# A mixture-of-experts stage on one core: router halves transposed and added on VectorE, combine weights turned and spread half a block of products later

## The chip, the core and the metric

The kernel runs on one core of a Trainium2 chip. TensorE (PE) multiplies matrices and transposes, VectorE (DVE) and ScalarE (ACT) work element by element, GpSimd (POOL) does small element work and issues the indirect gathers, SyncE (SP) issues the plain DMAs. The engines run side by side and meet at semaphores. The metric is the device time of one execution in microseconds (us), given as the median of several runs.

## The reference

The reference computes, over 10,000 nodes of width 768, two graph-attention layers (added to x) and then a mixture-of-experts feed-forward, which is the stage that is changed here:

```
xf = layernorm(x)                         # (10000, 768)
router_logits = xf @ gate_w               # 8 experts
scores = softmax(router_logits)
topk_w, topk_idx = top_k(scores, 2)
topk_w = topk_w / sum(topk_w)
combine = einsum("nk,nke->ne", topk_w, one_hot(topk_idx, 8))
h = gelu(einsum("nd,edh->enh", xf, w1) + b1)      # 48 hidden columns per expert
y = einsum("enh,ehd->end", h, w2) + b2
x = x + einsum("ne,end->nd", combine, y)
```

## The kernel before

Five stages follow one another: the edges are ordered, layer 1 and layer 2 of the graph attention run over the edges, the expert weights are prepared, and `moe_ffn` runs over all nodes. `moe_ffn` is the only function that the diff touches.

`moe_ffn` works in 20 groups of 512 nodes (4 tiles of 128). Float32 products are made from a rounded high part and a low remainder, so each product is three matmuls. The eight experts' 48 hidden columns stand side by side: 384 hidden columns in 3 chunks of 128.

For one group g, PE runs this body (the order of its queue is the order of the code):

- `hidden(g, w, m, part)`: the products of hidden chunk m, each chunk in two halves (parts 0 and 1) of nine matmuls of 512 columns, into the PSUM tile `H` (shown as `f_p_h`, L1706).
- `sums(g)`: the router's logits came out as 16 rows by 512 nodes (eight for the high part of the gate weights, eight for the low part). ACT copies them to `lg16`. For each tile one float32 matmul with a constant selection matrix `sel` turns 16 rows by 128 nodes into 128 nodes by 8 experts, which transposes and adds both halves at once (L1687). DVE copies the result (L1572) and goes on to the best two experts and the combine weights: `best_two` and `combine`, which end with the tile `cpad` (L1604).
- `weights_turn(g)`: four transposes of `cpad` (L1694), which wait for DVE; ACT copies the result to `ct` (L1485).
- `weights_spread(g)`: one matmul that spreads the weights over the hidden columns (L1699). DVE then scales the hidden chunks with them (L1609), ACT rounds the high parts (L1496), DVE takes the low parts (L1613), and `unit` multiplies them by the second weights.
- `turn(g+1, h)`: the normalised input of the next group is transposed in eight turns, h = 0 to 7, of three transposes each (L1670), into two PSUM tiles in alternation. ACT takes the high part out of such a tile (`high`, L1471), DVE the low part (`low`, L1558). Turn h waits until the low part of turn h - 2 is out, since it overwrites the same tile.
- `unit(g, u)`: the eight output pieces (L1716 is the bias product, L1722 the rest), added to the input by DVE (L1621) and stored by SP.
- `router(g+1)`: the logits of the next group (L1678, L1680).

The line in `turn` that matters for the order is this:

```python
wait(pe, lo_out, 8 * G + h - 1)
```

DVE's queue holds `best_two`, `combine`, the layer norm's moments of the next group (L1549), two scalings, a low part of the hidden, then low part 0 of the next group's turns, and so on. ACT's queue holds, after `weights_copy`, one normalisation, the second GELU, the high part of hidden chunk 0, and then high part 0 of the next turns. POOL adds the gathered rows to x (L1445) and computes the layer norm's scale. Before the first group POOL also fills the constants (L1411 to L1423) and only then starts the gathers of the first group (L1433).

Of the kernel before, what the change touches and what calls it, by code (L numbers as in the profile page):

```python
# [21 lines left out]
ALU = mybir.AluOpType  # L22
# [7 lines left out]
P = 128  # L30
# [6 lines left out]
TG = GE // P  # L37
# [4 lines left out]
EXPERTS, HID = 8, 48  # L42
# [18 lines left out]
def carried_wait(eng, passed, sem, value):  # L61

    eng.wait_ge(sem, value)
    eng.sem_inc(passed, 1)
# [1237 lines left out]
def moe_ffn(nc, a, d, s, out):  # L1302
# [3 lines left out]
    with ExitStack() as ctx:  # L1306
# [13 lines left out]
        b1 = k.sb("b1", [P, FC])  # L1320
        graw = k.sb("graw", [P, KC, EXPERTS])
        gate = k.sb("gate", [P, KC, 2, EXPERTS], F32R)
        sel = k.sb("sel", [2 * EXPERTS, EXPERTS])
        b2raw = k.sb("b2raw", [96, D])
        b2s = k.sb("b2s", [96, D], F32R)
        spread_f = k.sb("spread_f", [96, P])
# [1 line left out]
        cpad = k.sb("cpad", [P, TG, 96])  # L1328
        ct = k.sb("ct", [96, GE], F32R)
        lg16 = k.sb("lg16", [2 * EXPERTS, GE])  # L1330
        lg = k.sb("lg", [P, TG, EXPERTS])
        top = k.sb("top", [P, TG, 8])
        top_i = k.sb("top_i", [P, TG, 8], mybir.dt.uint32)
# [11 lines left out]
        ROW = [k.ps(f"p_row{i}") for i in range(3)]  # L1345
        raw_in, st = k.sems("s_raw", TG), k.sems("s_st", TG)
        x_in = [k.sems(f"s_x{w}_", TG) for w in range(2)]
        (passed_p, passed_v, staged, init, added, stat, mvr, vv, pw, ln, normed, turned, hi_out, lo_out, router_done, lg16_out,
         sums_done, dv, gap_done, tanh_done, comb_done, ct_done, ct_out, ce_done, h_done, gelu_done, scaled, hhi, hlo,
         unit_done, row_out, small_in, consts) = [  # L1350
            k.sem("s_" + n) for n in ("passed_p", "passed_v", "staged", "init", "added", "stat", "mvr", "vv", "pw", "ln", "normed", "turned",
                                      "hi", "lo", "router", "lg16", "sums", "dv", "gap", "tanh", "comb", "ct", "ct_out",
                                      "ce", "h", "gelu", "scaled", "hhi", "hlo", "unit", "row", "small", "consts")]
        block = k.block()
# [54 lines left out]
        @block.gpsimd  # L1409
        def _(pool):  # L1410
            pool.memset(b2raw[:], 0.0)  # L1411
            pool.memset(spread_f[:], 0.0)
            for n, v in enumerate((-0.5, EPS, -1.0)):
                pool.memset(ln_const[:, 2 * n:2 * n + 2], v)
            pool.memset(cpad[:], 0.0)
            pool.iota(iota_i[:], [[1, EXPERTS]], base=0, channel_multiplier=0)
            pool.memset(sel[:], 0.0).then_inc(consts, 1)
            pool.wait_ge(consts, 1)
            pool.affine_select(out=sel[:], in_=sel[:], compare_op=ALU.not_equal, fill=1.0, base=0,
                               pattern=[[-1, EXPERTS]], channel_multiplier=1).then_inc(init, 1)  # L1420
            pool.wait_ge(init, 1)
            pool.affine_select(out=sel[:], in_=sel[:], compare_op=ALU.not_equal, fill=1.0, base=-EXPERTS,
                               pattern=[[-1, EXPERTS]], channel_multiplier=1).then_inc(init, 1)  # L1423

            def group(G, W):
                wait(pool, ln, 2 * G)
                pool.tensor_copy(stage[:, W, :], s["pnode"][:, bass.ds(TG * G, TG)]).then_inc(staged, 1)

                def gather(tiles):
                    for t in tiles:  # L1430
                        wait(pool, turned, 8 * G - 8 + 2 * t + 2)
                        carried_wait(pool, passed_p, staged, G + 1)
                        pool.indirect_dma_start(raw[:, t, :], None, d["layer2"],  # L1433
                                                bass.IndirectOffsetOnAxis(ap=stage[:, W, t:t + 1], axis=0)).then_inc(raw_in[t], 16)

                start = isinstance(G, int) and G == 0
                gather(range(TG))
                for u in range(2):
                    r = 2 * G + u
                    for t in (2 * u, 2 * u + 1):  # L1440
                        if start:
                            continue
                        pool.wait_ge(raw_in[t], 16 * G + 16)
                        pool.wait_ge(x_in[W][t], 8 * (G - W) + 16)
                        pool.tensor_tensor(x1[:, W, t, :], x1[:, W, t, :], raw[:, t, :], ALU.add).then_inc(added, 1)  # L1445
                    pool.wait_ge(mvr, r + 1)
                    pool.tensor_tensor(rstd[:, u, :], mv[:, u, :, 1], ln_const[:, 2:4], ALU.add)
                    pool.tensor_tensor(nmr[:, u, :], mv[:, u, :, 0], ln_const[:, 4:6], ALU.mult).then_inc(vv, 1)
                    pool.wait_ge(vv, r + 1)
                    pool.tensor_tensor(rstd[:, u, :], rstd[:, u, :], ln_const[:, 0:2], ALU.pow).then_inc(pw, 1)  # L1450
                    pool.wait_ge(pw, r + 1)
                    pool.tensor_tensor(nmr[:, u, :], nmr[:, u, :], rstd[:, u, :], ALU.mult).then_inc(ln, 1)  # L1452

            group(0, 0)
            group(1, 1)
            with pool.Fori(1, NG // 2) as i:
                group(2 * i, 0)
                group(2 * i + 1, 1)
# [78 lines left out]
        def _(dve):  # L1537
# [20 lines left out]
                dve.tensor_tensor(v[:, 1], T[h % 2][:, 0:3 * P].rearrange("p (k j) -> p k j", k=3), v[:, 0].bitcast(F32),  # L1558
                                  ALU.subtract).then_inc(lo_out, 1)

            DV = 8

            def best_two(g):
                n = [DV * g]

                def step(ins):
                    n[0] = n[0] + 1
                    ins.then_inc(dv, 1)
                    dve.wait_ge(dv, n[0])

                dve.wait_ge(sums_done, g + 1)
                step(dve.tensor_copy(lg[:], R[:, 0:TG * EXPERTS].rearrange("p (t e) -> p t e", e=EXPERTS)))  # L1572
                dve.sem_inc(passed_v, 1)
                for t in range(TG):
                    ins = dve.max(top[:, t, :], lg[:, t, :])  # L1575
                step(ins)
                dve.tensor_tensor(gap[:], top[:, :, 0], top[:, :, 1], ALU.subtract).then_inc(gap_done, 1)  # L1577
                for t in range(TG):
                    ins = dve.max_index(top_i[:, t, :], top[:, t, :], lg[:, t, :])  # L1579
                step(ins)  # L1580
                step(dve.tensor_copy(top_f[:], top_i[:, :, 0:2]))  # L1581
                for j in range(2):
                    ins = dve.tensor_tensor(onehot[:, j, :, :], iota_f[:].unsqueeze(1).broadcast_to([P, TG, EXPERTS]),
                                            top_f[:, :, j:j + 1].broadcast_to([P, TG, EXPERTS]), ALU.is_equal)
                step(ins)

            def combine(g):
                n = [DV * g + 5]

                def step(ins):  # L1590
                    n[0] = n[0] + 1
                    ins.then_inc(dv, 1)
                    dve.wait_ge(dv, n[0])

                dve.wait_ge(tanh_done, g + 1)
                dve.tensor_scalar(wgt[:, 0, :], gap[:], 0.5, 0.5, ALU.mult, ALU.add)
                step(dve.tensor_scalar(wgt[:, 1, :], gap[:], -0.5, 0.5, ALU.mult, ALU.add))
                step(dve.tensor_tensor(onehot[:], onehot[:], wgt[:].unsqueeze(3).broadcast_to([P, 2, TG, EXPERTS]), ALU.mult))  # L1598
                step(dve.tensor_tensor(comb[:], onehot[:, 0], onehot[:, 1], ALU.add))
                dve.tensor_copy(comb_hi[:], comb[:]).then_inc(comb_done, 1)  # L1600
                dve.wait_ge(comb_done, 3 * g + 1)
                dve.tensor_copy(cpad[:, :, 0:2 * 32].rearrange("p t (n e) -> p t n e", n=2)[:, :, :, 0:EXPERTS],
                                comb_hi[:].bitcast(F32).unsqueeze(2).broadcast_to([P, TG, 2, EXPERTS])).then_inc(comb_done, 1)
                dve.tensor_tensor(cpad[:, :, 64:64 + EXPERTS], comb[:], comb_hi[:].bitcast(F32), ALU.subtract).then_inc(comb_done, 1)  # L1604
# [59 lines left out]
        def _(pe):  # L1664
# [17 lines left out]
                mm.then_inc(router_done, 1)  # L1682

            def sums(g):
                pe.wait_ge(lg16_out, g + 1)
                for t in range(TG):
                    mm = pe.matmul(R[:, t * EXPERTS:(t + 1) * EXPERTS], lg16[:, t * P:(t + 1) * P], sel[:],  # L1687
                                   start=True, stop=True, skip_group_check=True)
                mm.then_inc(sums_done, 1)

            def weights_turn(g):
# [35 lines left out]
            for h in range(8):  # L1727
                turn(0, h)
            pe.wait_ge(consts, 3)
            pe.wait_ge(init, 2)  # L1730
            router(0, 0)

            def body(g, w, first, last):
                hidden(g, w, 0, 0)
                sums(g)
                hidden(g, w, 0, 1)
                hidden(g, w, 1, 0)
                weights_turn(g)
                hidden(g, w, 1, 1)
                weights_spread(g)  # L1740
                hidden(g, w, 2, 0)
                if not last:
                    turn(g + 1, 0)
                hidden(g, w, 2, 1)
                if not last:
                    turn(g + 1, 1)
                    turn(g + 1, 2)
                for u in range(3):
                    unit(g, u, range(0, FC - 1))
                for u in range(8):  # L1750
# [53 lines left out]
```

## Time and profile before

| What | us |
|---|---|
| median of three runs | 1890.95 |
| lowest and highest run | 1887.07, 1891.32 |
| the profiled execution | 1895.49 |
| span of its instructions | 1893.8 |
| the expert stage: from its first input load (L1374) to the end | 1169.6 to 1893.8 |
| first sums (L1687) of the first and of the last group | 1207.62, 1864.20 |

In the page, PE is busy for 1579.6 us of the span (83%), DVE for 1187.4 (63%), POOL for 765.6 (40%) and ACT for 649.7 (34%); the granted clock is 0.897 of full speed on average, and 1.00 in the expert stage from 1205.5 us on. In a timeline, a row gives the start, the time from the first start to the last end of a run of like instructions, the engine, the line, what was written from what, how many, and in brackets how long the engine had been idle before and for whom. A matmul's end is modelled, so that a run's time overlaps the next row's start: where a run is unbroken, the starts count.

### The profile page before, as it was taken

To read this page: it belongs to the slowest core of one execution; us is meant where nothing else is said; L and a number is where in the kernel's file an instruction comes from. 1 tells how busy PE (TensorE), PEld (TensorE's weight loads), DVE (VectorE), ACT (ScalarE), POOL (GpSimd) and SP (SyncE) were. 2 spreads that over 40 slices of the span, in tenths; PEclk is the share of its full clock that TensorE was granted. 3 is DMA by queue.
4 is the path that set the end of the run, shared out by engine and by line. 5 is a ranking of instruction groups with operands and counts; after the bars stand their busy time and mean duration, and the time that the engine had idled before them with its cause. 6 is when DMAs were issued, how large, how long until landed. Compare 5 with 4: busy or idle time off the path is not lost. (4 is left out here: it accounts for less than half of the span.)

```text
span 1893.8 us, 26600 instructions
## 1 busy us (share of the span) xinstructions
PE 1579.6 (83%) x8558; PEld 1331.1 (70%) x8558; DVE 1187.4 (63%) x2468; ACT 649.7 (34%) x1077; POOL 765.6 (40%) x949
## 2 busy tenths in 40 slices
PE   1423789988889889229999996799999999999999
PEld 1312467767667677219999996588888888888888
DVE  7973677667777675165757562556656566565563
ACT  1023344545444453123222220423334334233241
POOL 2425666655556521334332301443343443433430
PEclk7556789988899988659999998799999999999999
DMA  9003224433344311563232313252443433534431
GB/s 189 1 2 81 75 76 96 95 79 64 84 87 95 82 39 38 91 115 101 81 112 83 117 58 130 68 182 100 138 161 108 159 132 116 183 100 131 169 101 67
DMA packets 115394, 188.55 MB, mean 100 GB/s; under 512 B 42306, under 2 KB 73282, under 8 KB 115204
## 3 DMA queue, kind: packets, MB, share of 16 engines
q1 hardware_dynamic: 95492, 109.03, 19.0%
q0 software_dynamic: 19840, 78.75, 16.7%
q8 instruction: 33, 0.54, 0.1%
q14 instruction: 29, 0.24, 0.1%
HBM read 124.66 MB, written 63.06 MB: 99 GB/s over the span
## 5 line engine op out<-in xcount | busy, mean ns | idle before, releaser
L866 PE MATMUL a_p_h<-a_xt,w1s 128*128 128x512 f32 x1080 | 287.0, 414 | 0.0
L1722 PE MATMUL f_p_row<-w1s,f_hs 128*128 128x384 f32 x1440 | 286.9, 338 | 0.0
L1276 PE MATMUL b_p_row<-b_w2s,b_xt 128*128 128x384 f32 x1440 | 275.6, 349 | 0.0
L1706 PE MATMUL f_p_h<-f_xt,w1s 128*128 128x512 f32 x1080 | 269.2, 397 | 0.0
L1276 PEld LDWEIGHTS b_p_row<-b_w2s,b_xt 128*128 128x128 f32 x1440 | 259.2, 193 | 0.4
L1722 PEld LDWEIGHTS f_p_row<-w1s,f_hs 128*128 128x128 f32 x1440 | 252.6, 188 | 0.0
L866 PEld LDWEIGHTS a_p_h<-a_xt,w1s 128*128 128x128 f32 x1080 | 206.3, 198 | 42.1
L1706 PEld LDWEIGHTS f_p_h<-f_xt,w1s 128*128 128x128 f32 x1080 | 198.5, 188 | 42.7
L1433 POOL DMA_INDIRECT f_raw<-layer,f_stage x80 | 77.6, 970 | 234.0 <-PE f_p_t L1670 231.5
L1558 DVE TENSOR_TENSOR f_xt<-f_p_t,f_xt 128x384 fp32r<-128x384 f32 x160 | 88.6, 554 | 111.6 <-ACT f_xt L1471 111.3
L1445 POOL TENSOR_TENSOR f_x<-f_x,f_raw 128x768 f32<-128x768 f32 x76 | 138.6, 1834 | 22.1 <-DMA f_x<-in_x_dram 22.0
L564 POOL TENSOR_TENSOR a_g<-a_neg_part,a_pos_part 128x512 f32<-128x512 f32 x60 | 78.0, 1300 | 165.2 <-ACT a_neg_part L697 164.8
L1621 DVE TENSOR_TENSOR f_res<-f_p_row,f_x 128x384 f32<-128x384 f32 x160 | 88.2, 552 | 56.0 <-PE f_p_row L1722 56.0
L1471 ACT ACTIVATE f_xt<-f_p_t 128x384 fp32r<-128x384 f32 x160 | 78.3, 489 | 121.0 <-PE f_p_t L1670 120.4
L539 POOL DMA_INDIRECT a_raw<-in_x_dram,a_stage x80 | 90.6, 1132 | 67.7 <-POOL a_stage L537 64.9
L1093 ACT ACTIVATE b_xt<-b_agg 128x512 fp32r<-128x512 f32 x60 | 37.9, 632 | 206.7 <-DVE b_agg L1181 206.7
L1670 PE MATMUL f_p_t<-ident,f_raw 128*128 128x128 f32 x480 | 77.9, 281 | 27.4 <-ACT f_raw L1465 27.4
L656 ACT ACTIVATE a_raw<-a_raw,a_nmr,a_rstd 128x768 f32<-128x768 f32 x80 | 77.5, 1017 | 65.2 <-POOL a_nmr L557 65.2
L866 PE MATMUL a_p_lg<-a_xd,v 128*8 128x256 f32 x360 | 63.6, 350 | 42.0 <-DVE a_xd L787 42.0
L541 POOL DMA_INDIRECT a_pstage<-node_pos,a_stage x80 | 86.6, 1082 | 25.9 <-issue 25.0
L859 PE MATMUL a_p_t<-ident,a_raw 128*128 128x128 f32 x480 | 75.6, 300 | 25.6 <-ACT a_raw L656 21.9
L1465 ACT ACTIVATE f_raw<-f_x,f_nmr,f_rstd 128x768 f32<-128x768 f32 x80 | 79.5, 1017 | 49.9 <-POOL f_nmr L1452 49.9
(251 smaller groups left out, 2729.8 us busy)
## 6 DMA issues: line engine op xcount, KB each, us to landing
f_x<-in_x_dram SPq DMA_DIRECT2D x80, 384.0 KB, 5.4
out_dram<-f_res SPq DMA_DIRECT2D x80, 384.0 KB, 5.8
layer<-a_rows SPq DMA_DIRECT2D x60, 256.0 KB, 3.3
layer<-b_rows SPq DMA_DIRECT2D x40, 384.0 KB, 2.3
o_key<-in_dst_dram SPq DMA_DIRECT2D x1, 2500.0 KB, 9.3
o_wraw<-in_L_gnn_W_dram SPq DMA_DIRECT2D x1, 2304.0 KB, 15.2
o_w2raw<-in_L_gnn_W_dram SPq DMA_DIRECT2D x8, 288.0 KB, 18.9
b_weights<-in_L_gnn_W_dram SPq DMA_DIRECT2D x8, 288.0 KB, 10.8
```

What stands on the lines that cost most here:

```text
L539: pool.indirect_dma_start(raw[:, j, :], None, a["x"], bass.IndirectOffsetOnAxis(ap=stage[:, j:j + 1], axis=0)).then_inc(raw_in[j], 16)
L541: pool.indirect_dma_start(pstage[:, j:j + 1], None, d["node_pos"], bass.IndirectOffsetOnAxis(ap=stage[:, j:j + 1], axis=0)).then_inc(pos_i ...
L564: pool.tensor_tensor(g1[:, m % 2, :], neg_part[:, m % 2, :], pos_part[:, m % 2, :], ALU.add).then_inc(g_done, 1)
L866: mm = pe.matmul(out, lhs(x), rhs(y), start=start and i == 0, stop=stop and i == 2, skip_group_check=lint)
L1276: mm = pe.matmul(ROW[u % 4][:, 0:HALF], xt[:, w, x, kk, t * P:(t + 1) * P], w2s[:, y, kk, h * HALF:(h + 1) * HALF], start=kk == 0 and i == ...
L1445: pool.tensor_tensor(x1[:, W, t, :], x1[:, W, t, :], raw[:, t, :], ALU.add).then_inc(added, 1)
L1465: act.activation(raw[:, t, :], x1[:, W, t, :], ACT.Identity, bias=nmr[:, t // 2, t % 2:t % 2 + 1], scale=rstd[:, t // 2, t % 2:t % 2 + 1]) ...
L1471: act.activation(xt[:, W, 0, 3 * (h % 2):3 * (h % 2) + 3, (h // 2) * P:(h // 2 + 1) * P], T[h % 2][:, 0:3 * P].rearrange("p (k j) -> p k j ...
L1558: dve.tensor_tensor(v[:, 1], T[h % 2][:, 0:3 * P].rearrange("p (k j) -> p k j", k=3), v[:, 0].bitcast(F32), ALU.subtract).then_inc(lo_out, 1)
L1621: dve.tensor_tensor(res[:, t, cols], ROW[u % 3][:, 0:HALF], x1[:, w, t, cols], ALU.add).then_inc(row_out, 1)
L1706: mm = pe.matmul(H[(w + m) % 2][:], s["f1"][:, x, kk, m * P:(m + 1) * P], xt[:, w, y, kk, :], start=kk == 0 and i == 0, stop=kk == KC - 1 ...
L1722: mm = pe.matmul(ROW[u % 3][:, 0:HALF], hs[:, x, m, t * P:(t + 1) * P], s["f2"][:, y, m, cols], start=False, stop=m == FC - 1 and i == 2, ...
```

## The change

The selection matrix goes. `sums` now transposes the 16 rows of each tile with the identity, so that both halves of the logits arrive side by side (128 nodes by 16), and DVE copies them into a new tile `halves` and adds the two halves in a second instruction. POOL no longer builds `sel` (one memset, two affine selects with a wait between and before them). PE's body is written in another order: the transposes of the combine weights and their spread each come half a chunk of products later, and the first three turns of the next group stand together behind the last half chunk, where before turn 0 stood between the two halves of the last chunk.

```diff
-            pool.iota(iota_i[:], [[1, EXPERTS]], base=0, channel_multiplier=0)
-            pool.memset(sel[:], 0.0).then_inc(consts, 1)
-            pool.wait_ge(consts, 1)
-            pool.affine_select(out=sel[:], ...).then_inc(init, 1)
-            pool.wait_ge(init, 1)
-            pool.affine_select(out=sel[:], ...).then_inc(init, 1)
+            pool.iota(iota_i[:], [[1, EXPERTS]], base=0, channel_multiplier=0).then_inc(consts, 1)
...
-                step(dve.tensor_copy(lg[:], R[:, 0:TG * EXPERTS].rearrange("p (t e) -> p t e", e=EXPERTS)))
+                step(dve.tensor_copy(halves[:], R[:, 0:2 * TG * EXPERTS].rearrange("p (t n e) -> p t n e", n=2, e=EXPERTS)))
+                step(dve.tensor_tensor(lg[:], halves[:, :, 0, :], halves[:, :, 1, :], ALU.add))
...
             def sums(g):
-                pe.wait_ge(lg16_out, g + 1)
+                carried_wait(pe, passed_t, lg16_out, g + 1)
                 for t in range(TG):
-                    mm = pe.matmul(R[:, t * EXPERTS:(t + 1) * EXPERTS], lg16[:, t * P:(t + 1) * P], sel[:],
-                                   start=True, stop=True, skip_group_check=True)
+                    mm = pe.transpose(R[:, 2 * t * EXPERTS:2 * (t + 1) * EXPERTS], lg16[:, t * P:(t + 1) * P],
+                                      s["ident"][0:2 * EXPERTS, 0:2 * EXPERTS])
                 mm.then_inc(sums_done, 1)
...
                 hidden(g, w, 1, 0)
+                hidden(g, w, 1, 1)
                 weights_turn(g)
-                hidden(g, w, 1, 1)
+                hidden(g, w, 2, 0)
                 weights_spread(g)
-                hidden(g, w, 2, 0)
-                if not last:
-                    turn(g + 1, 0)
                 hidden(g, w, 2, 1)
                 if not last:
-                    turn(g + 1, 1)
-                    turn(g + 1, 2)
+                    for h in range(3):
+                        turn(g + 1, h)
```

`carried_wait` (L61) is a wait and an increment of another semaphore by the same engine. PE's queue in the first group, from the first half chunk to the first output piece (L1687 sums, L1694 the combine weights' transposes, L1699 their spread, L1670 turns), before:

```order
L1706 MATMUL f_p_h<-f_xt,w1s 128x512 x9
L1687 MATMUL f_p_r<-f_sel,f_lg 128x8 x4
L1706 MATMUL f_p_h<-f_xt,w1s 128x512 x18
L1694 MATMUL f_p_r<-ident,f_cpad 96x128 x4
L1706 MATMUL f_p_h<-f_xt,w1s 128x512 x9
L1699 MATMUL f_p_r<-f_ct,f_spread_w 128x512
L1706 MATMUL f_p_h<-f_xt,w1s 128x512 x9
L1670 MATMUL f_p_t<-ident,f_raw 128x128 x3
L1706 MATMUL f_p_h<-f_xt,w1s 128x512 x9
L1670 MATMUL f_p_t<-ident,f_raw 128x128 x6
L1716 MATMUL f_p_row<-f_b2s,f_ct 128x384
```

And the same piece of PE's queue with the change (L1681 sums, L1688 the combine weights' transposes, L1693 their spread, L1664 turns):

```order
L1700 MATMUL f_p_h<-f_xt,w1s 128x512 x9
L1681 MATMUL f_p_r<-ident,f_lg 128x16 x4
L1700 MATMUL f_p_h<-f_xt,w1s 128x512 x27
L1688 MATMUL f_p_r<-ident,f_cpad 96x128 x4
L1700 MATMUL f_p_h<-f_xt,w1s 128x512 x9
L1693 MATMUL f_p_r<-f_ct,f_spread_w 128x512
L1700 MATMUL f_p_h<-f_xt,w1s 128x512 x9
L1664 MATMUL f_p_t<-ident,f_raw 128x128 x9
L1710 MATMUL f_p_row<-f_b2s,f_ct 128x384
```

Between the sums and the combine weights' transposes stand 27 products where there were 18, behind the spread 9 where there were 18, and the three turns are neighbours.

DVE's queue behind the sums in the first group, before:

```order
L1572 COPY f_lg<-f_p_r 128x32
L1575 MAX f_top<-f_lg 128x8 x4
L1577 TENSOR_TENSOR f_gap<-f_top 128x4
L1579 MAX_INDEX f_top_i<-f_top,f_lg 128x8 x4
L1581 CAST f_top_f<-f_top_i 128x8
```

And with the change, where L1565 is the copy and L1566 the addition:

```order
L1565 COPY f_halves<-f_p_r 128x64
L1566 TENSOR_TENSOR f_lg<-f_halves 128x32
L1569 MAX f_top<-f_lg 128x8 x4
L1571 TENSOR_TENSOR f_gap<-f_top 128x4
L1573 MAX_INDEX f_top_i<-f_top,f_lg 128x8 x4
```

One instruction is added, ahead of the search for the best two; nothing else of DVE's queue moves.

## Rows read from the trace of the kernel before

**Rows 1.** Windows: busy time by engine; PEclk is the granted clock.
```profile
1240.00:1861.00 621.00, 611.90 (x3291) 520.89 (x3290) 371.06 (x1040) 225.24 (x378) 241.13 (x299) 1.00 0.40 133
```
**Rows 2.** Waits in the expert stage: us in total, times, longest.
```profile
PE f_p_r L1694 <- DVE f_cpad L1604: 9.6, 19, 0.8
```
**Rows 3.** Timeline of PE, one group, sums to first output piece.
```profile
1518.64 1.05 PE L1687 MATMUL f_p_r<-f_sel,f_lg 16*128 16x8 f32 x8
1519.63 4.37 PE L1706 MATMUL f_p_h<-f_xt,w1s 128*128 128x512 f32 x18
1524.44 0.64 PE L1694 MATMUL f_p_r<-ident,f_cpad 128*96 128x128 f32 x4 [0.44 <-DVE f_cpad L1604]
1524.84 2.32 PE L1706 MATMUL f_p_h<-f_xt,w1s 128*128 128x512 f32 x9
1527.00 0.40 PE L1699 MATMUL f_p_r<-f_ct,f_spread_w 96*128 96x512 f32 x1
1527.23 2.25 PE L1706 MATMUL f_p_h<-f_xt,w1s 128*128 128x512 f32 x9
1529.32 0.49 PE L1670 MATMUL f_p_t<-ident,f_raw 128*128 128x128 f32 x3
1529.57 2.32 PE L1706 MATMUL f_p_h<-f_xt,w1s 128*128 128x512 f32 x9
...
1532.30 0.42 PE L1716 MATMUL f_p_row<-f_b2s,f_ct 96*128 96x384 f32 x1
```
**Rows 4.** Timeline of PE, the last three products ahead of that wait.
```profile
1523.16 0.84 PE L1706 MATMUL f_p_h<-f_xt,w1s 128*128 128x512 f32 x3
```
**Rows 5.** Timeline of DVE, from the search to the combine weights, group at 1483.90.
```profile
1485.33 0.37 DVE L1575 MAX8 f_top<-f_lg 128x8 f32<-128x8 f32 x4 [0.15 <-DVE f_lg L1572]
1485.74 1.77 DVE L1577 TENSOR_TENSOR f_gap<-f_top 128x4 f32<-128x4 f32 x1
...
1489.72 0.18 DVE L1604 TENSOR_TENSOR f_cpad<-f_comb,f_comb_hi 128x32 f32<-128x32 f32 x1
```
**Rows 6.** Timeline of POOL beside it.
```profile
1483.88 3.61 POOL L1445 TENSOR_TENSOR f_x<-f_x,f_raw 128x768 f32<-128x768 f32 x2
```
**Rows 7.** By source: durations min/median/max of DVE's line 1577.
```profile
L1577 DVE TENSOR_TENSOR f_gap<-f_top x20: 165/1509/1821, 1209.5 to 1866.0; 128x4 f32<-128x4 f32 x20
```
**Rows 8.** Timeline, all engines, turn 0 to its low part, group at 1483.90.
```profile
1494.84 0.49 PE L1670 MATMUL f_p_t<-ident,f_raw 128*128 128x128 f32 x3
...
1495.45 0.49 ACT L1471 ACTIVATE f_xt<-f_p_t 128x384 fp32r<-128x384 f32 x1 [1.14 <-PE f_p_t L1670]
...
1495.97 0.56 DVE L1558 TENSOR_TENSOR f_xt<-f_p_t,f_xt 128x384 fp32r<-128x384 f32 x1 [0.94 <-ACT f_xt L1471]
```
**Rows 9.** Timeline: POOL's constants and the chain from them.
```profile
1171.04 0.09 POOL L1417 MEMSET f_sel<- 16x8 f32 x1
...
1171.74 0.18 POOL L1427 COPY f_stage<-pnode 128x4 int32<-128x4 int32 x1
```
**Rows 10.** Chain that ended last, start of the stage.
```profile
1172.74 7.04 DMA f_raw<-layer,f_stage
...
1200.92 0.14 issue
```
**Rows 11.** Timeline of PE, last group.
```profile
1869.40 0.60 PE L1694 MATMUL f_p_r<-ident,f_cpad 128*96 128x128 f32 x4
1869.75 2.32 PE L1706 MATMUL f_p_h<-f_xt,w1s 128*128 128x512 f32 x9
```
**Rows 12.** Windows in layer 2, columns as in rows 1.
```profile
941.80:945.20 3.40, 2.48 (x17) 1.76 (x16) 3.32 (x4) 0.56 (x1) 2.23 (x2) 1.00 0.00 0
945.20:948.60 3.40, 3.40 (x12) 3.40 (x12) 1.88 (x2) 1.19 (x3) 2.49 (x4) 0.50 0.56 172
...
1005.40:1008.80 3.40, 2.50 (x17) 1.72 (x16) 3.37 (x5) 0.19 (x1) 1.86 (x2) 1.00 0.00 0
1008.80:1012.20 3.40, 3.40 (x21) 3.40 (x21) 2.54 (x4) 1.45 (x3) 2.62 (x3) 1.00 0.54 148
```

More of the change, by code:

```diff
@@ L1322, in moe_ffn @@
         gate = k.sb("gate", [P, KC, 2, EXPERTS], F32R)
-        sel = k.sb("sel", [2 * EXPERTS, EXPERTS])
         b2raw = k.sb("b2raw", [96, D])
@@ L1330, in moe_ffn @@
         lg16 = k.sb("lg16", [2 * EXPERTS, GE])
+        halves = k.sb("halves", [P, TG, 2, EXPERTS])
         lg = k.sb("lg", [P, TG, EXPERTS])
@@ L1347, in moe_ffn @@
         x_in = [k.sems(f"s_x{w}_", TG) for w in range(2)]
-        (passed_p, passed_v, staged, init, added, stat, mvr, vv, pw, ln, normed, turned, hi_out, lo_out, router_done, lg16_out,
+        (passed_p, passed_v, passed_t, staged, added, stat, mvr, vv, pw, ln, normed, turned, hi_out, lo_out, router_done, lg16_out,
          sums_done, dv, gap_done, tanh_done, comb_done, ct_done, ct_out, ce_done, h_done, gelu_done, scaled, hhi, hlo,
          unit_done, row_out, small_in, consts) = [
-            k.sem("s_" + n) for n in ("passed_p", "passed_v", "staged", "init", "added", "stat", "mvr", "vv", "pw", "ln", "normed", "turned",
+            k.sem("s_" + n) for n in ("passed_p", "passed_v", "passed_t", "staged", "added", "stat", "mvr", "vv", "pw", "ln", "normed", "turned",
                                       "hi", "lo", "router", "lg16", "sums", "dv", "gap", "tanh", "comb", "ct", "ct_out",
@@ L1415, in _ @@
             pool.memset(cpad[:], 0.0)
-            pool.iota(iota_i[:], [[1, EXPERTS]], base=0, channel_multiplier=0)
-            pool.memset(sel[:], 0.0).then_inc(consts, 1)
-            pool.wait_ge(consts, 1)
-            pool.affine_select(out=sel[:], in_=sel[:], compare_op=ALU.not_equal, fill=1.0, base=0,
-                               pattern=[[-1, EXPERTS]], channel_multiplier=1).then_inc(init, 1)
-            pool.wait_ge(init, 1)
-            pool.affine_select(out=sel[:], in_=sel[:], compare_op=ALU.not_equal, fill=1.0, base=-EXPERTS,
-                               pattern=[[-1, EXPERTS]], channel_multiplier=1).then_inc(init, 1)
+            pool.iota(iota_i[:], [[1, EXPERTS]], base=0, channel_multiplier=0).then_inc(consts, 1)
             def group(G, W):
@@ L1559, in low @@
                                   ALU.subtract).then_inc(lo_out, 1)
-            DV = 8
+            DV = 9
             def best_two(g):
@@ L1587, in combine @@
             def combine(g):
-                n = [DV * g + 5]
+                n = [DV * g + 6]
                 def step(ins):
@@ L1729, in _ @@
             pe.wait_ge(consts, 3)
-            pe.wait_ge(init, 2)
             router(0, 0)
```

## The prediction

> **What bounds the kernel now.** I read the windows first: from 1240 to 1861 us PE is busy 611.90 of 621.00 us at a granted clock of 1.00, and the next engine, DVE, only 371.06 [rows 1]. So in the expert stage time is worth something only on PE: fewer or shorter PE instructions, or less waiting of PE. The waits came next: in the whole stage PE waits in one place again and again, at the transposes of the combine weights (L1694), 19 times, 9.6 us in all, for DVE's `cpad` [rows 2]. Then the timeline of one group on PE, in which each term can be counted from start to start [rows 3].
>
> The shown wait is a little short. The three last products ahead of it start within 0.84 us with a modelled tail [rows 4]: at 0.23 us from start to start they begin at 1523.16, 1523.39 and 1523.62, and the next could have begun at about 1523.84. The transposes begin at 1524.44 [rows 3], so PE loses 0.60 us where the row says 0.44: 0.16 more. The mean of the 19 waits, 9.6 / 19 = 0.51, is then a loss of 0.67 us a group.
>
> **The sums.** Now 1518.64 to 1519.63, 0.99 us for four float32 matmuls, which show as eight instructions [rows 3]. The change issues four transposes; L1694's show as one instruction each. They are the nearest rows: 0.40 us behind a wait (1524.44 to 1524.84 [rows 3]), 0.35 without one (1869.40 to 1869.75 [rows 11]). I take 0.40, a gain of 0.59; the bounds are 0.35 and the old 0.99. The carried wait adds one semaphore increment on PE, which no row shows; I take nothing, with up to 0.1 us as the upper end, the size of one transpose (0.40 / 4). The first nine products behind transposes take 2.16 us (1524.84 to 1527.00) and nine in an unbroken stream 2.09 (1527.23 to 1529.32) [rows 3].
>
> **The addition on DVE.** In the group whose search begins at 1485.33, the subtraction L1577 is issued at 1485.74 and takes 1.77 us; it ends with POOL's two additions L1445, which run from 1483.88 to 1487.49 [rows 5, 6]. Its median is 1509 ns and its minimum 165 [rows 7], so a DVE subtraction of two SBUF operands is held while POOL adds. The new addition is of that kind. The Trainium skill, "GPSIMD Engine Reference", section "1. Specifications", says that VectorE and GpSimd share SBUF interfaces and contend when a DVE instruction has two SBUF inputs; the trace agrees for L1577, and by that rule the addition is held too. Worked out from the rows: the addition takes the search's place, 0.59 sooner by the shorter sums, so it is issued near 1484.8, while the first of POOL's two additions runs until about 1485.69 (half of 3.61). If DVE gets in between the two, the search starts near 1485.9 and the subtraction is held to 1487.49 as before: `cpad` is ready at 1489.90 (1489.72 + 0.18) as before. If DVE is held to the end of the second, a wait of 0.15 and the search of 0.41 (1485.33 to 1485.74) come behind 1487.49, and with some 0.1 for the next step `cpad` is ready at about 1490.57, 0.67 later.
>
> **The combine weights later.** From the start of the sums, PE reaches the transposes at 0.40 + 2.16 + 2 x 2.09 = 6.74 us. In the group of [rows 3] they could start 5.80 us after the sums did (1518.64 to 1524.44), which is when `cpad` was ready; in the average group 0.07 later, and at worst 0.67 more: 6.54. So the loss of 0.67 goes in either case, and 0.05 more since the transposes then run unheld (0.35 for 0.40). The spread keeps its nine products behind them, the cover of ACT's copy to `ct`.
>
> **What is late next: turn 2.** Turn 2 overwrites turn 0's tile and waits until DVE has taken low part 0. Before, turn 0 stood ahead of nine products and its chain was covered. Now turns 0, 1 and 2 are neighbours. The chain in the trace, with ACT and DVE both idle and waiting: turn 0 starts at 1494.84, ACT's high part at 1495.45 (0.61 later), DVE's low part at 1495.97 (0.52 later) and takes 0.56 [rows 8]. From DVE's result to PE's start I take 0.08 us, between nothing and the 0.14 of the step "issue" between a low part and the first router [rows 10]. So turn 2 starts 1.77 us behind turn 0 instead of 0.50 (two turns of 0.25: 1529.32 to 1529.57 [rows 3]): a new stall of 1.27 us in 19 groups. Both engines are free then as they were: turn 0 stood 2.32 us behind the spread (1527.00 to 1529.32 [rows 3]), and still does (0.23 + 2.09), with ACT idle for 1.14 and DVE for 0.94 us ahead of it [rows 8]. Behind the stall the hidden's low parts come as long before the first output piece as they did, so I add no further wait.
>
> **The sum for one group.** Gained: 0.59 (sums), 0.67 + 0.05 (wait and held transposes), 0.07 (the nine products behind turn 0 now stand in a stream), 0.02 (the three turns took 0.25 + 0.57, the latter 1532.30 - 1529.57 - 2.16 [rows 3]; now 0.25 + 0.25 + 0.30, turn 2 at the pace behind a wait). Lost: 0.04 (the first nine products behind the new sums, 2.16 for 2.12, the latter 1523.84 - 1519.63 - 2.09) and 1.27. Net gain 0.09, times 19 = 1.7 us.
>
> **The two ends.** At the start POOL's copy of the gather indices moves from 1171.74 to 1171.04, where the memset of `sel` began [rows 9], and the gathers, 7.04 us to landing, head the chain to the first router [rows 10]: 0.70 gained, at least 0. The last group has no turns and had no wait: 0.55 gained by the sums, less about 0.1 at the first output piece, which now follows the spread more closely: 0.45, between 0 and 0.6.
>
> Total: 1.7 + 0.7 + 0.45 = about 3 us. The profiled execution took 1895.49 us, of which the span is 1893.8; it would take 1892.5. It lies 4.5 us above the median of 1890.95, so the forecast for the median is 1888. About 0.3% (5.7 us) is what a measurement of this kernel can tell from no change, so this is no change that could be told.
>
> The bounds for this case: sums 0.05 better or, from the old row, 0.59 worse a group, increment 0.1, the stall 0.1 to either side. 19 x 0.15 = 3 better, and 19 x 0.2 = 4 worse with the ends at nothing (1.2) from the rows near the values taken: 1885 to 1894. The full old cost of the sums is a rival.
>
> **Rivals.**
> - *The clock falls (slower).* Place: turns 0 to 2. With the stall PE runs nothing but nine transposes for about 2.1 us (1.77 + 0.30). For it: in layer 2 a stretch with PE busy 2.48 of 3.40 us is followed by one at 0.50 (1.2 instead of 2.4 GHz), in which 12 matmuls start where 21 do at 1.00 in the same time [rows 12]: 3.40 x 9 / 21 = 1.5 us lost. Against it: the like stretch at 1005.40, busy 2.50, kept 1.00 [rows 12], and so did all 19 waits of the expert stage [rows 1, 2]. It decides from six falls on (9 > 3 + 5.7): with ten, 1888 + 15 = 1903. The Trainium skill, "TensorE: Matmul & The Clock Gate", section "Part 4: PE-mode transpose", says that the full clock does not engage in transpose mode, which speaks for falls here; the rows of the expert stage do not show one yet. Chance 0.08.
> - *The stall is much smaller.* If turn 2's chain is half hidden, 0.6 x 19 = 12 us come back: 1876. Nothing in the rows shortens it; turn 0 is followed by turn 1 alone. With no stall, 24 us: 1864. Chance 0.11.
> - *The change doesn't shorten the sums.* If the transposes of 16 rows take as long as the old matmuls, 0.59 x 20 = 12 us are lost again: 1900. Against it: each transpose of L1694 shows as one instruction, and four take 0.35 to 0.40 [rows 3, 11]. Chance 0.07.
> - *The wait at the combine weights stays.* If `cpad` comes 0.3 us later than at worst above, 19 x 0.25 = 5: 1893. Chance 0.06.
>
> **How the numbers follow.** The likeliest case has 0.68, at 1888, from 1885 to 1894. Faster by over 0.3% (below 1885.3): the small stall's 0.11 and 0.13 of the likeliest case, whose terms a few tenths could move (the three runs alone lie 4 us apart), 0.24. Slower (above 1896.6): 0.07 of the clock, 0.06 of the sums, 0.01 of the rest, 0.14. Within: 0.62. The range reaches into the rivals on both sides, 1881 to 1898: a third of the stall back (0.37 x 19 = 7), and most of the sums' gain gone.
>
> **What would show it.** PE's wait at the combine weights' transposes gone; a new wait of PE at a turn for DVE's low part, 19 times, a mean near 1.1 to 1.3 us; the sums at about 0.4 us in four instructions; DVE's addition long wherever POOL adds; clock 1.00 throughout. Wrong if the period between two groups' sums, now 34.56 us (1207.62 to 1864.20 in 19), changes by over 0.3 us, or if PE waits elsewhere.

## The result, and the profile after

The changed kernel takes 1887.26 us (median of 20 runs, 1885.09 to 1891.71) where the kernel before takes 1891.24 (20 runs, 1887.07 to 1896.09). The ratio is 0.9979, with a 95% interval of 0.9973 to 0.9985: faster by 4.0 us, between 2.8 and 5.1. That is a difference which 20 runs can tell from none, though it is below 0.3%. The profiled execution took 1887.43 us, with a span of 1885.7.

The waits of PE come first. PE's rows in the expert stage (us in total, times, longest), which answer to [rows 2]:

```profile
PE f_p_t L1664 <- DVE f_xt L1551: 17.7, 19, 0.9
PE f_p_t L1664 <- ACT f_raw L1458: 1.5, 1, 1.5
PE f_p_r L1672 <- DVE f_xt L1551: 1.3, 1, 1.3
```

The last two rows are single waits ahead of the first group. The 19 waits at the combine weights' transposes are gone, and 19 others stand in their place, at a turn (L1664) for DVE's low part (L1551). They are longer: 0.93 us each by the row, where the old ones were 0.51. One group on PE, which answers to [rows 3]:

```profile
1513.45 0.42 PE L1681 MATMUL f_p_r<-ident,f_lg 16*128 16x16 f32 x4
1513.80 6.42 PE L1700 MATMUL f_p_h<-f_xt,w1s 128*128 128x512 f32 x27
1520.06 0.60 PE L1688 MATMUL f_p_r<-ident,f_cpad 128*96 128x128 f32 x4
1520.41 2.30 PE L1700 MATMUL f_p_h<-f_xt,w1s 128*128 128x512 f32 x9
1522.55 0.39 PE L1693 MATMUL f_p_r<-f_ct,f_spread_w 96*128 96x512 f32 x1
1522.78 2.21 PE L1700 MATMUL f_p_h<-f_xt,w1s 128*128 128x512 f32 x9
1524.83 0.82 PE L1664 MATMUL f_p_t<-ident,f_raw 128*128 128x128 f32 x6
1526.58 0.55 PE L1664 MATMUL f_p_t<-ident,f_raw 128*128 128x128 f32 x3 [0.93 <-DVE f_xt L1551]
1526.88 0.42 PE L1710 MATMUL f_p_row<-f_b2s,f_ct 96*128 96x384 f32 x1
```

The sums take 0.35 us (1513.45 to 1513.80) where they took 0.99. The 27 products run without a pause into the combine weights' transposes. Then turns 0 and 1 run, and turn 2 starts 1.75 us behind turn 0. From the sums to the first output piece it is 13.43 us, where [rows 3] have 13.66.

The first and the last sums of the changed kernel, from PE's timeline:

```profile
1204.53 0.42 PE L1681 MATMUL f_p_r<-ident,f_lg 16*128 16x16 f32 x4
...
1856.43 0.42 PE L1681 MATMUL f_p_r<-ident,f_lg 16*128 16x16 f32 x4
```

That is a period of 34.31 us (651.90 / 19) where it was 34.56. The granted clock stays at 1.00 (2.4 GHz); the window, with the columns of [rows 1]:

```profile
1240.00:1861.00 621.00, 604.29 (x3240) 515.18 (x3239) 382.58 (x1080) 221.79 (x380) 246.71 (x295) 1.00 0.40 132
```

PE is busy for less of the same time than before (604.29 for 611.90): the change takes work off PE and pays with idle time.

In these two executions the stage shortened by about 5.7 us: 4.68 in the 19 periods (656.58 and 651.90); 0.64 from POOL's first memset to the first sums (1169.65 to 1207.62 before, 1167.20 to 1204.53 after); and 0.33 from the last group's sums to the end (29.60 and 29.27). The other 2.4 us between the spans lie ahead of the stage, which the change doesn't touch. The medians say 4.0.

### The profile page after: what moved, and what is told of

It is laid out like the page before. It is cut to its first block and busy times, and to the rows that moved or that the text cites. A ratio compares the mean times of both kernels' runs of the same rounds, so it can differ in the third digit from the quotient of the medians.

```text
span 1885.7 us, 26619 instructions
## 1 busy us (share of the span) xinstructions
PE 1565.6 (83%) x8478; PEld 1320.9 (70%) x8478; DVE 1198.8 (64%) x2488; ACT 644.6 (34%) x1077; POOL 772.0 (41%) x946
## 5 line engine op out<-in xcount | busy, mean ns | idle before, releaser
L1700 PE MATMUL f_p_h<-f_xt,w1s 128*128 128x512 f32 x1080 | 262.8, 394 | 0.0
L1426 POOL DMA_INDIRECT f_raw<-layer,f_stage x80 | 85.9, 1074 | 220.1 <-PE f_p_t L1664 217.5
L1551 DVE TENSOR_TENSOR f_xt<-f_p_t,f_xt 128x384 fp32r<-128x384 f32 x160 | 88.6, 554 | 113.9 <-ACT f_xt L1464 113.6
L1664 PE MATMUL f_p_t<-ident,f_raw 128*128 128x128 f32 x480 | 79.1, 283 | 44.2 <-ACT f_raw L1458 26.6
L1664 PEld LDWEIGHTS f_p_t<-ident,f_raw 128*128 128x128 f32 x480 | 59.7, 144 | 57.6 <-ACT f_raw L1458 28.1
```

Of the source, the lines that this page charges most:

```text
L1426: pool.indirect_dma_start(raw[:, t, :], None, d["layer2"], bass.IndirectOffsetOnAxis(ap=stage[:, W, t:t + 1], axis=0)).then_inc(raw_in[t], 16)
L1664: mm = pe.transpose(T[h % 2][:, kk * P:(kk + 1) * P], raw[:, t, (3 * (h % 2) + kk) * P:(3 * (h % 2) + kk + 1) * P], s["ident"][:])
L1700: mm = pe.matmul(H[(w + m) % 2][:], s["f1"][:, x, kk, m * P:(m + 1) * P], xt[:, w, y, kk, :], start=kk == 0 and i == 0, stop=kk == KC - 1 ...
```

## The experiments

### Each half of the change alone

The first takes the sums, the addition and POOL's shorter constants, and keeps PE's order of before:

```diff
                 hidden(g, w, 1, 0)
-                hidden(g, w, 1, 1)
                 weights_turn(g)
-                hidden(g, w, 2, 0)
+                hidden(g, w, 1, 1)
                 weights_spread(g)
+                hidden(g, w, 2, 0)
+                if not last:
+                    turn(g + 1, 0)
                 hidden(g, w, 2, 1)
                 if not last:
-                    for h in range(3):
-                        turn(g + 1, h)
+                    turn(g + 1, 1)
+                    turn(g + 1, 2)
```

> The sums, the addition on DVE and POOL's constants of the change, in PE's order of before. Theory: the combine weights end when POOL's additions end, not when the sums do, so sums shorter by 0.6 us only make PE wait 0.6 us longer at the combine weights' transposes: a period of 34.5 us as before, about 0.7 us less at the start and 0.5 in the last group, 1890 us, no change. Rival: the combine weights follow the sums, the period falls by 0.6 us, 12 us less: 1879.

Measured: 1890.25 us (11 runs) beside 1891.22 before, ratio 0.9995 (0.9986 to 1.0004): no change. PE's wait at the combine weights doubled, and the period is 34.52 (1204.38 to 1860.18). PE's row of the waits, and PE, POOL and DVE in the group at 1307.71:

```profile
PE f_p_r L1688 <- DVE f_cpad L1598: 21.2, 19, 1.6
```
```profile
1307.71 0.42 PE L1681 MATMUL f_p_r<-ident,f_lg 16*128 16x16 f32 x4
1308.06 4.38 PE L1700 MATMUL f_p_h<-f_xt,w1s 128*128 128x512 f32 x18
1313.87 0.64 PE L1688 MATMUL f_p_r<-ident,f_cpad 128*96 128x128 f32 x4 [1.44 <-DVE f_cpad L1598]
...
1307.77 3.63 POOL L1438 TENSOR_TENSOR f_x<-f_x,f_raw 128x768 f32<-128x768 f32 x2
...
1308.43 1.23 DVE L1566 TENSOR_TENSOR f_lg<-f_halves 128x32 f32<-128x32 f32 x1
1310.21 1.21 DVE L1571 TENSOR_TENSOR f_gap<-f_top 128x4 f32<-128x4 f32 x1
```

POOL's two additions run from 1307.77 to 1311.40. DVE's addition ends at 1309.66, in the middle of that stretch, and its subtraction (1310.21 + 1.21 = 1311.42) at its end. In the first 19 groups of this run, of the kernel before and of the changed kernel, the subtraction ends within 0.03 us of the end of one of POOL's additions; in the last group, where POOL adds nothing, it takes 0.17. The combine weights follow POOL, not the sums: what PE saves in the sums (0.64 us) it waits for behind the next 18 products (1.12 us a group by the row, where it was 0.51).

The second keeps the old sums and POOL's constants, and takes only the new order (the diff above, the other way round, on the kernel before).

> The old sums (float32 matmuls with the selection matrix) in the changed order of PE. Theory: no wait at the combine weights, the pause at turn 2 as in the changed kernel, and the sums dearer by 0.63 us in 20 groups and POOL's constants by 0.7 us at the start: 13 us over the changed kernel, 1900, so 9 us over before. Neither half of the change is worth anything alone. Rival: the order alone already gives the gain, 1887 to 1891.

Measured: 1898.40 us (5 runs), ratio to before 1.0044 (1.0031 to 1.0058), slower by 7 us by the medians and 8 by the ratio. The period is 34.91 (1203.37 to 1866.74). PE waits at turn 2 exactly as in the changed kernel:

```profile
PE f_p_t L1670 <- DVE f_xt L1558: 17.7, 19, 0.9
```

So the order alone loses 0.35 us a group: the pause that it makes at turn 2 costs more than the pause that it removes. The sums alone gain nothing that shows. Together they gain 0.25 a group, since the order puts 27 products where POOL's hold on DVE can be waited out, and only then are shorter sums shorter time: 34.91 - 34.31 = 0.60 us a group is what the sums are worth in that order.

### Turn 0 back ahead of the last half chunk

```diff
                 weights_spread(g)
+                if not last:
+                    turn(g + 1, 0)
                 hidden(g, w, 2, 1)
                 if not last:
-                    for h in range(3):
-                        turn(g + 1, h)
+                    turn(g + 1, 1)
+                    turn(g + 1, 2)
```

> The changed kernel, with turn 0 put back ahead of the last half chunk of products (behind the spread). Theory: the new wait of PE at turn 2 for DVE's low part is the price that the change pays, 1.20 us from start to start where neighbours take 0.11, so about 1.1 us in 19 groups. Nine products (2.16 us) cover its chain of 1.75 us but for the hidden's high and low parts that ACT and DVE then do first: about 0.1 us stays. With 0.09 for products broken once more, 0.95 us a group come back: about 18 us under the changed kernel, 1869, and the wait at turn 2 under 0.2 us each. Rival: the wait only moves, to the first output piece or to turn 3, and less than half (under 9 us) comes back.

Measured: 1867.72 us (4 runs, 1866.32 to 1869.0), ratio to before 0.9878 (0.9863 to 0.9893): 23 us under the kernel before, and 20 under the changed kernel by the medians. The period is 33.33 (1203.35 to 1836.70), 0.98 less than the changed kernel's. The group at 1503:

```profile
1509.94 0.60 PE L1688 MATMUL f_p_r<-ident,f_cpad 128*96 128x128 f32 x4
1510.30 2.30 PE L1700 MATMUL f_p_h<-f_xt,w1s 128*128 128x512 f32 x9
1512.43 0.40 PE L1693 MATMUL f_p_r<-f_ct,f_spread_w 96*128 96x512 f32 x1
1512.67 0.49 PE L1664 MATMUL f_p_t<-ident,f_raw 128*128 128x128 f32 x3
1512.91 2.32 PE L1700 MATMUL f_p_h<-f_xt,w1s 128*128 128x512 f32 x9
1515.08 0.94 PE L1664 MATMUL f_p_t<-ident,f_raw 128*128 128x128 f32 x6
1515.78 0.42 PE L1710 MATMUL f_p_row<-f_b2s,f_ct 96*128 96x384 f32 x1
```

The six transposes of turns 1 and 2 take 0.70 us to the next row where 0.57 was the unheld time in [rows 3]: of the stall, about 0.1 is left, as expected, and the waits name no turn for DVE's low part any more. The rival, that the wait moves elsewhere, falls: from the first output piece to the next sums the group takes 20.88 us, and 20.87 in the changed kernel (means of 19 groups). So the stall at turn 2 is what the change pays, and it buys nothing: turn 0 could have stayed where it was.

### The addition with one operand from PSUM

```diff
-                step(dve.tensor_copy(halves[:], R[:, 0:2 * TG * EXPERTS].rearrange("p (t n e) -> p t n e", n=2, e=EXPERTS)))
-                step(dve.tensor_tensor(lg[:], halves[:, :, 0, :], halves[:, :, 1, :], ALU.add))
+                both = R[:, 0:2 * TG * EXPERTS].rearrange("p (t n e) -> p t n e", n=2, e=EXPERTS)
+                step(dve.tensor_copy(halves[:, :, 1, :], both[:, :, 1, :]))
+                step(dve.tensor_tensor(lg[:], both[:, :, 0, :], halves[:, :, 1, :], ALU.add))
```

> The changed kernel, with only one half of the logits copied to SBUF and the addition's other operand read from PSUM. Theory: DVE is held by POOL's additions only with two SBUF operands (or in a copy between SBUF tiles), so the addition takes about 0.2 us where it took 0.73 to 1.48, and the subtraction behind the search is held instead; the time stays within 0.3% of the changed kernel, 1887, since nothing on PE waits for it. Rival: any DVE addition is held beside POOL's, and it takes 0.7 us or more again.

The addition by source (durations min/median/max), first in the changed kernel, then with the operand from PSUM, and there the subtraction behind the search; last, two rows of one group of that run:

```profile
L1566 DVE TENSOR_TENSOR f_lg<-f_halves x20: 194/931/1483, 1205.2 to 1857.1; 128x32 f32<-128x32 f32 x20
```
```profile
L1567 DVE TENSOR_TENSOR f_lg<-f_p_r,f_halves x20: 190/191/192, 1209.2 to 1861.2; 128x32 f32<-128x32 f32 x20
L1572 DVE TENSOR_TENSOR f_gap<-f_top x20: 165/1786/1877, 1210.0 to 1862.0; 128x4 f32<-128x4 f32 x20
```
```profile
1484.45 0.17 DVE L1572 TENSOR_TENSOR f_gap<-f_top 128x4 f32<-128x4 f32 x1
...
1485.21 1.22 DVE L1576 CAST f_top_f<-f_top_i 128x8 f32<-128x8 uint32 x1
```

With one operand from PSUM the addition takes 0.19 us in all 20 groups; with both in SBUF its median is 0.93. The hold moves on. In 11 of the 19 groups in which POOL adds it falls on the subtraction, the next instruction with two SBUF operands. In the other 8 the subtraction is over about when POOL's first addition ends, and the cast of the indices, which reads one SBUF tile and writes another, is held to the end of the second, for 1.16 to 1.55 us where it takes 0.17 otherwise. So two SBUF operands are not the only way into the hold, as the theory allowed for copies. The Trainium skill, "SBUF — State Buffer", section "Who interferes with whom", says that a DVE instruction with at most one SBUF input, outside the two-port modes, does not contend with GpSimd; the rows of the addition agree, and whether the cast ran in such a mode no row shows.

The single run took 1891.58 us, 4.3 over the changed kernel's median. The 19 groups are not longer: from the first addition to the last it is 652.0 us (1209.2 to 1861.2), and 651.9 in the changed kernel (1205.2 to 1857.1). Between the two profiled executions 3.7 us lie ahead of the expert stage (POOL's first memset at 1170.90 and 1167.20) and 0.3 between that memset and the first sums.

### Four turns as neighbours

```diff
-                    for h in range(3):
+                    for h in range(4):
                         turn(g + 1, h)
...
-                    if not last and u < 5:
-                        turn(g + 1, 3 + u)
+                    if not last and u < 4:
+                        turn(g + 1, 4 + u)
```

> The changed kernel with turns 0 to 3 as neighbours (turn 3 taken from behind the first output piece). It asks whether a longer stretch without products lowers TensorE's clock. Theory: turn 3 waits for low part 1, which stands on DVE behind the hidden's second low part and third scaling, about 1.7 us behind turn 2, so the period grows from 34.3 to about 36 us, 19 x 1.7 = 32 us over the changed kernel, 1919, at a granted clock of 1.00. Rival: the clock falls to 0.50 behind the longer pause in most groups, up to 1.5 us each more: 1940 or above, with windows under 1.00 in the expert stage.

Measured: 1935.63 us (2 runs, 1934.14 and 1937.11), ratio to before 1.0216 (1.0184 to 1.0248); the kernel before took 1895.41 us beside these two runs. It is nearer to the rival (1940 or above) than to the theory (1919). Two groups in windows, then the stretches of one pause and of what follows it (columns as in [rows 1]):

```profile
1463.00:1498.00 35.00, 32.90 (x178) 28.19 (x177) 21.26 (x59) 12.16 (x21) 13.80 (x18) 1.00 0.40 133
1498.30:1535.30 37.00, 34.90 (x180) 29.94 (x179) 21.26 (x59) 12.15 (x21) 14.29 (x18) 0.95 0.39 127
...
1509.60:1513.00 3.40, 1.41 (x10) 0.89 (x8) 2.50 (x5) 2.35 (x5) 1.52 (x1) 1.00 0.00 0
1513.00:1516.40 3.40, 3.30 (x12) 3.30 (x13) 1.75 (x4) 2.83 (x5) 0.94 (x1) 0.51 0.33 116
1516.40:1519.80 3.40, 3.40 (x22) 3.37 (x21) 0.30 (x2) 0.05 (x1) 0.00 (x0) 0.99 0.32 116
```
```profile
1462.75 0.42 PE L1681 MATMUL f_p_r<-ident,f_lg 16*128 16x16 f32 x4
...
1498.26 0.42 PE L1681 MATMUL f_p_r<-ident,f_lg 16*128 16x16 f32 x4
...
1535.31 0.42 PE L1681 MATMUL f_p_r<-ident,f_lg 16*128 16x16 f32 x4
```

A group at full clock takes 35.51 us (1462.75 to 1498.26), 1.2 more than in the changed kernel where 1.7 was expected. Where the clock falls behind the pause, to 0.51 on average over the next 3.4 us (1.2 GHz for nearly all of it), a group takes 37.05 (1498.26 to 1535.31): 1.5 us more. In the clock's record of this execution it fell in 15 of the 19 groups with turns: 15 x 1.5 + 19 x 1.2 = 45 of the 46.4 us by which the 19 periods are longer than the changed kernel's (1204.81 to 1903.12, 698.31 for 651.90). What stood ahead in the group shown: turns 0 to 2 and two pauses, for low part 0 and for low part 1, PE busy for 1.41 of 3.40 us. In the other four groups the same turns and pauses were followed by 1.00, and what tells them apart is open. In the changed kernel, with one pause, PE is busy for 2.47 of 3.40 us in the group shown, and the clock fell in no group (1.00 from 1205 to 1861):

```profile
1524.80:1528.20 3.40, 2.47 (x17) 2.20 (x16) 2.49 (x5) 2.36 (x5) 1.51 (x1) 1.00 0.00 0
```

The theory's length of the pause was right (turn 3 starts 1.72 us behind turn 2 in a group at full clock, 1475.87 to 1477.59, where 1.7 was expected), its clock of 1.00 was not.

## Why the prediction came out as it did

The forecast was 1888 with a range of 1881 to 1898, and the time is 1887.26. It was forecast as no change that could be told; over 20 runs the difference is 4.0 us, faster, inside 0.3%. That the time came within 1 us of the forecast is in part luck: the stage shortened by 5.7 us in the two profiled executions where about 3 was forecast. Step by step:

- **The sums.** Forecast 0.40 us, measured 0.35: 0.05 better. The carried wait cost nothing that shows: from the nine products ahead to the sums it is 2.13 us in both kernels (1516.51 to 1518.64 before, 1511.32 to 1513.45 after).
- **The addition on DVE.** Forecast: held while POOL adds, with two ways left open, that DVE gets in between POOL's two additions or that it doesn't. It does: in the first 19 groups of the changed kernel the addition ends within 0.06 us of the end of POOL's first one (median 0.93 us) and the subtraction within 0.03 of the end of the second, as with the sums alone.
- **The wait at the combine weights.** Forecast gone, and it is; the transposes then take 0.35 us (1520.06 to 1520.41), as taken from [rows 11].
- **The stall at turn 2.** Forecast 1.77 us from turn 0 to turn 2, measured 1.75 (1524.83 to 1526.58), in 19 groups. The mean of 0.93 in the row of the waits is under the 1.1 to 1.3 that were to show it; by the starts the stall is 1.09, as turn 2 starts 1.20 us behind the last transpose of turn 1, where neighbours start 0.11 apart. It was the largest term of the sum, and the experiment with turn 0 put back showed its price: 0.98 us a period.
- **The pace of the products** was mis-sized, and this is the step that failed. The forecast took 2.16 + 2 x 2.09 = 6.34 us for the 27 products and 2.16 and 2.09 for the nine and nine behind them. Measured: 6.26 (1513.80 to 1520.06), 2.14 and 2.05. Together 0.14 us a group, against a net gain of 0.09 that was forecast. The rows chosen were those of nine products behind a wait and behind the spread, the latter counted twice. The last group of the kernel before, which has no wait, holds longer streams:

```profile
1865.18 4.38 PE L1706 MATMUL f_p_h<-f_xt,w1s 128*128 128x512 f32 x18
...
1872.14 4.29 PE L1706 MATMUL f_p_h<-f_xt,w1s 128*128 128x512 f32 x18
1876.27 0.34 PE L1716 MATMUL f_p_row<-f_b2s,f_ct 96*128 96x384 f32 x1
```

The 18 behind the sums take 4.22 us (1865.18 to 1869.40 [rows 11]), and the 18 behind the spread 4.13, so that the second nine of them take 2.04: 4.22 + 2.04 = 6.26. The size of the 27 was there to be read. That of the nine behind the spread was not: they take 2.05 us in the changed kernel and 2.06 with the sums alone, and 2.09 in the kernel before and with the order alone (means of 19 groups), so the pace goes with the new sums and not with the order or the missing wait. Why is open.
- **The two ends.** The start gained 0.64 where 0.70 was forecast. The last group reached its first output piece 0.70 us sooner (1867.80 - 1856.43 = 11.37 for 1876.27 - 1864.20 = 12.07), of which 0.33 was left at the end, where 0.45 was forecast: the first piece took 1.53 us (1867.80 to 1869.33) for 1.23 before, since DVE's second low part of the hidden was out only at 1868.64; 0.1 had been taken off for that.
- **The rivals.** The clock did not fall. Its price, 1.5 us a fall, and that it can fall here, were confirmed where the pause was made longer. The small stall and the dear sums did not come. The wait at the combine weights did not stay.

In sum, a net of 0.09 a group was forecast from 1.40 us gained and 1.31 lost, and 0.25 was measured: 0.28 up to the first output piece (13.72 and 13.44, means of 19 groups), of which 0.03 went again behind it (20.83 and 20.87 to the next sums). The difference of two large terms is exact only as far as the smaller terms beside them are.

## What to carry to other kernels

When work that PE waits for is moved later, read what it passes: here the order put three turns side by side that share two tiles, and a larger pause took the place of the one that was removed. Test both halves of such a change alone and the one edit that undoes its price; leaving turn 0 where it was is worth five times the change (1867.72 us for 1887.26, from 1891.24). An engine that shortens its work ahead of a wait gains nothing as long as another one sets when the wait ends.

## What the runs showed of the hardware that was not expected

- With four turns as neighbours and two pauses the clock fell in 15 of 19 groups, with three turns and one pause in none of 19. In the stretches shown, PE busy for 1.41 of 3.40 us at 1.00 was followed by 0.51, PE busy for 2.47 by no fall. In layer 2 of the kernel before, 2.48 of 3.40 was followed by a fall once and 2.50 was not [rows 12], so a busy share alone doesn't tell.
- Four transposes of 16 rows by 128 start about 0.06 us apart, those of 128 by 128 0.11 apart. With the way into the next product, four of either kind take 0.35 us (1513.80 - 1513.45, and 1520.41 - 1520.06 for those of 128 by 96 columns).
- DVE gets in between two POOL instructions that follow one another without a gap: the held addition ended within 0.06 us of the end of POOL's first addition in 19 of 19 groups. One operand from PSUM took it out of the hold in 19 of 19.
